# One VectorE step reordered in a fused token-embedding, attention and feed-forward kernel

**Profiler page.** The page is one execution under the profiler, slowest core; times in us unless marked ns, Lnnn a source line. Parts: engine busy times, 40 slices in busy tenths (PEclk is TensorE's granted clock), DMA queues, the critical chain, the costliest instruction groups (busy, mean ns, idle before and its releaser), DMA issues.

```text
span 536.9 us, 16134 instructions
## 1 busy us (share of the span) xinstructions
PE 466.5 (87%) x5636; PEld 362.6 (68%) x5636; DVE 436.0 (81%) x1657; ACT 373.9 (70%) x630; POOL 344.4 (64%) x410
## 2 busy tenths in 40 slices
PE   0677799999999999999999999999998999977753
PEld 0455577777777777777777777777776777755542
DVE  1256788888888988888888888888987889877787
ACT  0325677878777888878777777778887887844630
POOL 5466567666777676776767766776666677321664
PEclk9989999999999999999999999999999999988655
DMA  3111111111111111111111111111111111000344
GB/s 107 23 25 24 26 27 25 25 24 20 20 19 20 19 24 24 24 24 24 24 24 24 24 21 20 21 18 19 20 24 24 24 24 24 1 2 3 79 117 117
DMA packets 23716, 15.80 MB, mean 29 GB/s; under 512 B 18832, under 2 KB 21520, under 8 KB 23568
## 3 DMA queue, kind: packets, MB, share of 16 engines
q0 software_dynamic: 6144, 9.97, 12.8%
q1 hardware_dynamic: 17552, 5.58, 3.8%
HBM read 11.08 MB, written 4.19 MB: 28 GB/s over the span
## 4 chain that ended last, share of the span: by engine, by line
DVE 37%; PE 23%; issue 19%; POOL 10%; ACT 4%; DMA 3%; DVEq 3%; POOLq 0%; ACTq 0%; SPq 0%
DVE st L507 7%; DVE neg_max L612 6%; POOL rs L313 5%; DVE mv L514 5%; DVE s L529 4%; PE psum L915 4%; POOL G L305 3%; PE psum L920 2%; DVE rm L704 2%; ACT prob L464 2%; DVE R L709 2%; PE psum L863 2%; PE psum L927 2%; DVE x L529 2%; PE psum L871 2%
## 5 line engine op out<-in xcount | busy, mean ns | idle before, releaser
L313 POOL TENSOR_TENSOR rs<-ve,minus_half 128x4 f32<-128x4 f32 x96 | 101.1, 1053 | 102.7 <-DVE ve L517 102.2
L305 POOL DMA_INDIRECT G<-table,idx x128 | 125.3, 979 | 40.2 <-issue 36.6
L612 DVE TENSOR_REDUCE neg_max<-psum 128x4 f32<-128x512 f32 x128 | 84.2, 680 | 3.1 <-PE psum L863 3.1
L784 PE MATMUL psum<-wt,hid 128*128 128x64 f32 x512 | 68.8, 291 | 2.0 <-ACT hid L457 2.0
L784 PEld LDWEIGHTS psum<-wt,hid 128*128 128x128 f32 x512 | 64.5, 205 | 5.9 <-ACT hid L457 2.4
L464 ACT ACTIVATE prob<-psum 128x512 f32<-128x512 f32 x128 | 66.1, 602 | 1.8 <-PE psum L826 1.5
L863 PE MATMUL psum<-k_s,q_s 32*128 32x128 f32 x1024 | 38.4, 287 | 12.4 <-ACT prob L464 12.3
L863 PEld LDWEIGHTS psum<-k_s,q_s 32*128 32x128 f32 x1024 | 32.8, 190 | 19.7 <-issue 14.1
L672 DVE TENSOR_SCALAR k_s<-psum,wt 128x512 f32<-128x512 f32 x32 | 24.0, 750 | 26.2 <-PE psum L920 26.2
L464 ACT ACT_TABLE_LOAD x32 | 41.1, 1283 | 6.0 <-PE psum L826 5.5
L457 ACT ACT_TABLE_LOAD x31 | 39.8, 1283 | 7.8 <-PE psum L951 7.3
(11 more groups left out here) (112 smaller groups left out, 1068.0 us busy)
## 6 DMA issues: line engine op xcount, KB each, us to landing
out<-R SPq DMA_DIRECT2D x11, 256.0 KB, 2.9
G<-table,idx POOLq DMA_INDIRECT x128
wt<-packed SPq DMA_DIRECT2D x1, 1028.0 KB, 4.9
out<-R SPq DMA_DIRECT2D x2, 512.0 KB, 4.1
q_s<-max_t SPq DMA_DIRECT2D x32, 8.0 KB
out<-R SPq DMA_DIRECT2D x2, 128.0 KB, 2.6
ids_sb<-ids SPq DMA_DIRECT2D x1, 64.0 KB, 1.8
```

The costliest lines, as they stand in the source:

```text
L305: pool.indirect_dma_start(G[par][:, b, :], None, table, bass.IndirectOffsetOnAxis(ap=idx[par][:, b:b + 1], axis=0),).then_inc(gathered[par ...
L313: pool.tensor_tensor(rs[:, :], ve[:, :], minus_half[:, :], ALU.pow).then_inc(S[dst], 1)
L612: dve.tensor_reduce(neg_max[:, GB * h:GB * h + GB], bank[h].rearrange("p (b k) -> p b k", b=GB), AX, ALU.max, negate=True).then_inc(S["max ...
L784: last = mm(bank[ffn_bank(d) + 1][:, s * D:(s + 1) * D], hid[:, m, slot(s)[0]], w["w_2"][:, m * D:(m + 1) * D], start=(m == 0), stop=(m == 1))
```

**Starting point.**

| what | value |
|---|---|
| time, median of 3 runs | 539.29 us (539.18 to 540.79) |
| the profiled execution | 538.85 us, span 536.9 us |
| busy: PE / DVE / ACT / POOL | 466.5 (87%) / 436.0 (81%) / 373.9 (70%) / 344.4 (64%) us |
| chain that ended last | DVE 37%, PE 23%, issue 19%, POOL 10%, ACT 4% |
| 120 to 240 us: PE / DVE / ACT / POOL busy | 115.47 / 105.44 / 97.57 / 84.94 us, granted clock 1.00 |

**Reference program.**

```python
h = tok(ids)                          # gather, three small GELU products, fuse, first norm
h = h + attn(_layernorm(h))           # second norm, q, k, v, softmax, output projection
h = h + ffn(_layernorm(h))            # third norm, routed feed-forward

def ffn(x):                           # cut
    weights = x @ wr + br             # one routing weight for each token
    sel = the 63 tokens of a sequence with the largest weights
    y = (gelu(sel @ w1 + b1) @ w2 + b2) * weights[sel]
    return x + scatter(y)
```

**Patch.** On VectorE the attention residual (`h2`), which stood at the start of the step for group d, stands near the end of the step before, for e, right behind the statistics of a's second norm; the moments and the centring of the second norm follow it there, and then the statistics of the third norm. In the last steps (`late`) the residual stays at the start. The moments and centring of the third norm stand ahead of the first row maximum, and `x3` is scaled right behind `x2`, ahead of the last two row maxima. On TensorE the transposition of `x3` stands ahead of that of the row maxima, and the first feed-forward product stands right behind k, ahead of the transpositions of the attention output and of `fused`. On ScalarE the copy of the transposed `x3` stands ahead of `q_s`. A wait on `y_ready` that only the unrolled steps had is made in every step.

```diff
# ScalarE
+                if on(d):
+                    wait(act, "x3t_ready", 1, d)
+                    act.activation(x3t[:, :], bank[ffn_bank(d) + 1][:, 0:2 * P], ACT.Copy
+                                   ).then_inc(S["x3t_out"], 1)
                 if on(b):
 
                     wait(act, "q_ready", 2, b)
...
-                if on(d):
-                    wait(act, "x3t_ready", 1, d)
-                    act.activation(x3t[:, :], bank[ffn_bank(d) + 1][:, 0:2 * P], ACT.Copy
-                                   ).then_inc(S["x3t_out"], 1)
# VectorE
+            def residual(d):
+
+                wait(dve, "wo_ready", 1, d)
+                dve.tensor_tensor(of(R, d), of(R, d),
+                                  wo_bank(d)[:, 0:GB * D].rearrange("p (b d) -> p b d", b=GB),
+                                  ALU.add).then_inc(S["h2_ready"], 1)
...
-                if on(d):
-
-                    wait(dve, "wo_ready", 1, d)
-                    dve.tensor_tensor(of(R, d), of(R, d),
-                                      wo_bank(d)[:, 0:GB * D].rearrange("p (b d) -> p b d", b=GB),
-                                      ALU.add).then_inc(S["h2_ready"], 1)
-                if on(b):
-                    moments(st2, mv2, ve2, "st2_ready", "mv2_ready", "ve2_ready", b)
-                    center(c2, of(R, b), mv2, "c2_ready")
-                if on(d):
+                if on(d) and late(i):
+                    residual(d)
                     wait(dve, "h2_ready", 1, d, alone=True)
                     stats(kept(d), st3, "st3_ready", d)
-                if on(c):
-                    maxima(c, (0,))
                 if on(d):
                     moments(st3, mv3, ve3, "st3_ready", "mv3_ready", "ve3_ready", d)
                     center(c3, of(R, d), mv3, "c3_ready")
+                if on(c):
+                    maxima(c, (0,))
                 if on(c):
                     maxima(c, (1,))
...
                     scale(x2, c2, rs2, "x2_ready")
-                if on(c):
-                    maxima(c, (2, 3))
-                if late(i):
-                    add_routed(1 if i == NG else 4)
                 if on(d):
                     wait(dve, "rs3_ready", 1, d)
...
                     scale(x3, c3, rs3, "x3_ready")
+                if on(c):
+                    maxima(c, (2, 3))
+                if late(i):
+                    add_routed(1 if i == NG else 4)
...
                     stats(kept(a), st2, "st2_ready", a)
+                if on(e) and not late(i + 1):
+                    residual(e)
+                if on(a):
+                    moments(st2, mv2, ve2, "st2_ready", "mv2_ready", "ve2_ready", a)
+                    center(c2, of(R, a), mv2, "c2_ready")
+                if on(e) and not late(i + 1):
+                    wait(dve, "h2_ready", 1, e, alone=True)
+                    stats(kept(e), st3, "st3_ready", e)
                 if on(d):
                     wait(dve, "xw_ready", 1, d)
# TensorE
-                    ends(pe, "y_ready", 1, a - 5)
+                    wait(pe, "y_ready", 1, a - 5)
...
                     values_back(e)
+                if on(d):
+                    wait(pe, "x3_ready", 1, d)
...
+                    last.then_inc(S["x3t_ready"], 1)
                 if on(c):
                     wait(pe, "max_ready", GB, c)
...
                            ).then_inc(S["k_ready"], 1)
                 if on(d):
-                    wait(pe, "x3_ready", 1, d)
...
-                    last.then_inc(S["x3t_ready"], 1)
-                if on(e):
-                    attention_t(e)
...
-                    last.then_inc(S["ft_ready"], 1)
-                if on(d):
 
                     wait(pe, "x3t_out", 1, d)
...
                                ).then_inc(S["f1_ready"], 1)
+                if on(e):
+                    attention_t(e)
+                if on(e) and late(i):
+                    project(e)
...
+                if on(a):
+                    wait(pe, "fused_ready", 1, a)
...
+                    last.then_inc(S["ft_ready"], 1)
```

More of the change, by code:

```diff
@@ L905, in step @@
                     values_back(e)
+                if on(d):
+                    wait(pe, "x3_ready", 1, d)
+                    ends(pe, "catv_ready", 1, d + 4)
+                    for j in range(2):
+                        last = mm(bank[ffn_bank(d) + 1][:, j * P:(j + 1) * P],
+                                  x3[:, 2 * j:2 * j + 2, :].rearrange("p r d -> p (r d)"),
+                                  ident, start=True, stop=True, is_transpose=True)
+                    last.then_inc(S["x3t_ready"], 1)
                 if on(c):
@@ L923, in step @@
                 if on(d):
-                    wait(pe, "x3_ready", 1, d)
[L925 to L929, removed]
-                    last.then_inc(S["x3t_ready"], 1)
+                    wait(pe, "x3t_out", 1, d)
+                    ends(pe, "fused_ready", 1, d + 4)
+                    for m in range(2):
+                        for r in range(2):
+                            rows = slice(r * D, r * D + D)
+                            mm(bank[ffn_bank(d) + r][:, m * 2 * P:(m + 1) * 2 * P],
+                               w["w_1"][rows, m * P:(m + 1) * P], x3t[rows, :],
+                               start=True, stop=True, tile_position=(r * D, 0)
+                               ).then_inc(S["f1_ready"], 1)
                 if on(e):
```

**Forecast.** A closed loop of TensorE and VectorE was taken to bound the kernel; +0.41, -0.44 and +1.13 us sum to +1.10 us a step, times 28 is 31 us, and 539.3 + 31 = 570 us, between 558 and 577.

**Outcome.** The kernel now needs 4.4% more time.

The changed kernel takes 562.95 us (median of 8 runs, 562.07 to 564.48) against 539.09 us (536.78 to 541.0) for the kernel before, timed beside it: a ratio of 1.0444 with a 95% interval of 1.0419 to 1.0468, 23.9 us more. The profiled execution took 566.37 us with a span of 564.3 us; it is a little longer than any of the eight.

The account below looks back on a forecast made before the run.

Parts of the forecast that it names:

- one closed loop sets the step: Mid-span, TensorE from maxima's transposition to fused's, then VectorE from first-norm statistics to last maximum, fill the 14.42 us step without slack.
- VectorE's new order brings nothing by itself: Residual, second norm's centring and third norm's statistics only change order inside VectorE's half of the loop: no gain there.
- VectorE would stand idle for about 1 us: Between the last maximum and first-norm statistics, VectorE has only attention output and k_s left, so idles about 1 us.
- The sum of +1.10 us a step: Net lengthening of the loop from three moved operations, over 28 steps (i = 2 to 29): 31 us.
- product enters TensorE's half: First feed-forward product comes between k and the transposition of fused, lengthening the loop by 1.13 us a step.
- transposition of x3 leaves it: The transposition of x3 moves out of TensorE's half of the loop, shortening it by 0.44 us a step.
- x3 scaled ahead of the last maxima: Scaling of x3 now stands ahead of the last two maxima, inside VectorE's half: +0.41 us a step.
- rest of VectorE's order: The other reordered VectorE operations stay inside its half of the loop and were predicted to change nothing there.
- The way to the other side: If TensorE's queue bounds, earlier exponentials remove the scores' 12.3 us wait: about 527 us; chance of faster 0.09.

**Why the prediction was right, and which of its terms were too large.**

The main cause of the measured slowdown (562.95 against 539.09 us) is the place of the first feed-forward product, on TensorE and not in VectorE's order. It now stands ahead of the transposition of `fused` (the token embedding's output), for which VectorE's first norm waits. With that product alone put back behind the transposition the changed kernel took 540.7 us, 1.0018 of the kernel before (0.9999 to 1.0036).

**That one closed loop sets the step** was right. The loop runs on TensorE from the transposition of the row maxima over q and k to the transposition of `fused`, and on VectorE from the first norm's statistics to the last maximum. The two halves plus a hand-over of 0.06 to 0.20 us account for the step in every kernel that was run (medians): 2.36 + 11.92 us of a step of 14.35 us before, 2.95 + 12.17 of 15.21 us after. Two details were looser. VectorE's half was given 12.05 us up to the last maximum; that is the time to the next transposition, and the maximum ended 0.05 us earlier. And the loop is not of two engines only: in the chain that ended last in the changed kernel, the step also goes through POOL's raising of the first norm's variance to a power (1.05 us at 230.22), for which VectorE waits 0.35 us.

**That VectorE's new order brings nothing by itself** was right to within half a per cent: that order alone, with the wait for `y_ready`, took 1.0053 of before (1.0014 to 1.0091). VectorE's half fell slightly with it, from 11.92 to 11.83 us. That is a net figure: VectorE's copy of the indices takes 0.06 to 0.07 us up to the next start with that order, where it took 0.26 to 0.35 us before, and other operations take most of this back (last section).

**That VectorE would stand idle for about 1 us** between the attention output and the first norm's statistics was right. In one step of the changed kernel it waits 0.88 us for k, ahead of `k_s` (its scaled copy of k), and then 0.73 us for `fused`; before, `k_s` alone had waited, 0.57 us, so 1.04 us are new. The line of the kernel before:

```profile
246.63 0.75 DVE L672 TENSOR_SCALAR k_s<-psum,wt 128x512 f32<-128x512 f32 x1 [0.57 <-PE psum L920]
```

**The sum of +1.10 us a step was too large**, and this is the step that failed in size: over the 28 steps with a feed-forward and an embedding in flight together it gave 31 us and 570 us, and 23.9 us were measured. Three terms had been taken as busy times of rows, and what the loop feels is the distance to the next start. In the table, the first two terms are read from the distance between the maxima's transposition and the first norm's statistics, the other two from the distance between these statistics and the end of the last maximum:

| term | predicted | measured | from |
|---|---|---|---|
| product enters TensorE's half | +1.13 | +0.85 | 2.95 with it, 2.10 with it put back |
| transposition of x3 leaves it | -0.44 | -0.26 | 2.36 before, 2.10 with the product put back |
| x3 scaled ahead of the last maxima | +0.41 | +0.33 | 12.16 with the product put back, 11.83 with VectorE's order alone |
| rest of VectorE's order | 0 | -0.09 | 11.92 before, 11.83 with that order alone |
| sum | +1.10 | +0.83 | 28 steps: 23 us |

The four measured terms add up to the change of the two halves by the way they are formed, so their sum is no second proof; the check is that 28 x 0.83 = 23 us is close to the 23.9 us measured. The product takes 0.96 us from its start to the next start (226.86 to 227.82) and not 1.13 us. Most of the rest lies in k, which takes 0.43 us to the next start ahead of the product (226.43 to 226.86) and 0.53 us where the product is put back (243.66 to 244.19). About 0.05 us is hidden: with the product put back the statistics no longer follow the transposition of `fused` but `k_s`, and start 0.58 us behind that transposition where they start 0.53 us behind it after the change (medians). Only the first term is shown by a single move. The two x3 terms compare kernels that also differ in other places; the rows bear them out, with 0.27 us from the start of x3's transposition to the next start (232.07 to 232.34 before) and 0.33 us from that of one scaling (230.61 to 230.94 before). The Trainium skill says of the profile's times (Perfetto Trace Analysis, Optimizing Scalar/DVE Operations) that a VectorE or ScalarE instruction's profiled latency is about twice the engine-busy time of its data access, since the write acknowledgement overlaps the next instruction. The trace agrees that instructions overlap: the scalings of x2 and x3, 0.41 us each where they stand alone, show 0.75 us as a pair in the changed kernel and 0.66 us to the next start (238.80 to 239.46). No run here shows the factor of two.

**The way to the other side did not open.** It held that TensorE's queue bounds and that the scores' wait for the exponentials would go. That wait did fall, from 12.3 to 6.0 us, and the time rose by 23.9 us all the same. TensorE's queue does not set the step on its own.

**What the prediction took for granted**, without a word, is that the product finds its operand ready. That held in the changed kernel, where the product waits 1.6 us in all for ScalarE's copy of x3; the change makes that copy earlier too. With the product moved alone in the kernel before, it waits for that copy in every step (0.47 us in the step read) and the kernel took 589.57 us against 540.25, a loss twice as large.

**What the prediction left out** is the wait for `y_ready`, TensorE's wait for the feed-forward output `Y`. The end of `Y` on VectorE lies 8.2 us behind the start of the first norm's statistics where it was 6.4 us, and TensorE waits for it 24.0 us in total, which looks like the whole loss. The line of the kernel before, whose statistics started at 233.11:

```profile
239.05 0.41 DVE L603 TENSOR_TENSOR Y<-psum,wt 128x256 f32 x1
```

That wait is not the loss: with `Y` made early and the rest as changed the kernel took 561.32 us (1.0420 of before, 1.0379 to 1.0461), since TensorE then waits for the last maximum. The path over `Y` is as long as the path over the maxima, 12.26 us from the statistics to the transposition against 12.17 us to the last maximum's end, and the step fell by 0.09 us without it.

**What to carry to other kernels.**

Find the closed loop in which each engine waits for the other, and ask of every moved instruction into which side of it it goes; an instruction is free only where its engine waits for something that the move does not delay. Size the term by the distance from its start to the next start, not by its busy time, look for what would bound next (here `k_s`), and check that the moved instruction finds its operand ready in its new place. A wait in the list that is as long as the loss is not yet its cause: make its releaser early and see whether the time or only the name of the wait changes.

**What the hardware showed besides.**

- Order decides whether the latency of another engine is hidden. In the kernel before with the product alone moved, TensorE's 0.47 us of waiting for ScalarE's copy of x3 came into the open, together with the product's own 1.07 us up to the next start, and the kernel took 589.57 us, 1.0922 of before (1.0904 to 1.0940).
- VectorE's copy of four indices per partition took 0.15 us at 236.72 in the changed kernel, where POOL stood idle between two of its operations. It took 0.35 us at 225.15 in the kernel before, where POOL's addition into `u` ran from 224.74 to 225.47. The Trainium skill says that the two engines share a read port of the on-chip memory (Perfetto Trace Analysis, Optimizing Scalar/DVE Operations). The two traces fit that: the slow copy ended 0.03 us behind POOL's addition (225.50 against 225.47), and so, by 0.02 to 0.03 us, did each of the 22 copies of the kernel before from 138.89 us on. The time is moved rather than saved. In VectorE's new order the sum that adds the norm's epsilon (L517) stands beside that addition; it took 0.26 us at 235.05 in the changed kernel, again 0.03 us past the addition's end (235.28), and 0.17 us at its two other places in that step (229.86 and 237.18). Not every operation of POOL does this: with `Y` made early the copy took 0.17 us at 246.21, while POOL raised a variance to its power. No run here isolated the port.
